# A one-hot sort in place of scattered rows, and router features made in the gating stage

**Profiler page.** One profiled execution on the slowest core, in us unless ns is written; L12 is line 12 of the kernel. 1 busy time (PEld: TensorE's weight loads), 2 busy tenths in 40 slices (PEclk: granted clock), 3 DMA queues, 4 the chain that ended last, 5 costly groups with the idle time before them and its releaser, 6 DMA issues. The chain is left out here.

```text
span 962.3 us, 17630 instructions
## 1 busy us (share of the span) xinstructions
PE 743.5 (77%) x6185; PEld 515.8 (54%) x6185; DVE 581.9 (60%) x1267; ACT 382.8 (40%) x698; POOL 363.2 (38%) x338
## 2 busy tenths in 40 slices
PE   6927379977999999469999957434009999999991
PEld 5516235553333333237777736333008999999991
DVE  2275847767955655739999945654534555555553
ACT  0323224435445544347777734312124333333330
POOL 5020502331333333326666640367761333333331
PEclk9869579977999999779999979655558999999996
DMA  9310033300000000035444400300341101110107
GB/s 268 91 51 24 0 38 46 46 7 1 0 2 1 0 1 1 1 55 72 61 70 63 70 14 1 126 21 27 107 139 34 29 24 29 25 28 25 26 14 136
DMA packets 134737, 42.67 MB, mean 44 GB/s; under 512 B 119022, under 2 KB 130414, under 8 KB 134638
## 3 DMA queue, kind: packets, MB, share of 16 engines
q1 hardware_dynamic: 123950, 34.29, 18.8%
q0 software_dynamic: 4608, 4.79, 1.5%
q10 hardware_dynamic: 6096, 2.47, 1.0%
HBM read 22.05 MB, written 7.96 MB: 31 GB/s over the span
## 5 line engine op out<-in xcount | busy, mean ns | idle before, releaser
L1354 POOL DMA_INDIRECT outs<-x_yg,x_yid x80 | 76.6, 957 | 150.6 <-DVE x_yg L1452 138.4
L1414 PE MATMUL PS<-w,x_hid 128*128 x960 | 125.9, 270 | 0.0
L1368 ACT ACTIVATE x_sil<-PS 128x512 f32<-128x512 f32 x120 | 71.6, 597 | 132.6 <-PE PS L1400 132.6
L1414 PEld LDWEIGHTS PS<-w,x_hid 128*128 128x128 f32 x960 | 119.4, 191 | 3.6
L1399 PE MATMUL PS<-x_xs,whi 128*128 128x256 f16 x440 | 104.6, 276 | 1.0 <-DVE x_xs L1441 1.0
L1400 PE MATMUL PS<-x_xs,wlo 128*128 128x256 f16 x440 | 104.2, 275 | 0.0
L1460 DVE TENSOR_TENSOR x_hid<-x_sil,PS 128x512 f32<-128x512 f32 x80 | 55.0, 688 | 68.1 <-ACT x_sil L1368 68.1
L1840 POOL TENSOR_TENSOR d_hwo<-d_tq,d_wb 128x512 f32<-128x512 f32 (+1 forms) x40 | 50.6, 1264 | 119.2 <-DVE d_tq L1717 67.1
L1717 DVE TENSOR_TENSOR d_tq<-d_sil,PS 128x512 f32<-128x512 f32 (+2 forms) x88 | 60.1, 684 | 55.9 <-ACT d_sil L1794 55.7
L1794 ACT ACTIVATE d_sil<-PS 128x512 f32<-128x512 f32 (+2 forms) x88 | 52.5, 598 | 74.9 <-PE PS L1540 73.8
L1152 POOL DMA_INDIRECT rows<-ROW,r_pos x64 | 68.6, 1072 | 26.4 <-issue 18.6
(11 more groups left out here) (318 smaller groups left out, 1595.5 us busy)
## 6 DMA issues: line engine op xcount, KB each, us to landing
KB<-in_w SPq DMA_DIRECT2D x8, 704.0 KB, 5.3
KB<-e_kq SPq DMA_DIRECT2D x72, 64.0 KB, 2.8
VBE<-e_vs SPq DMA_DIRECT2D x36, 128.0 KB, 3.7
IM<-in_x SPq DMA_DIRECT2D x8, 512.0 KB, 11.6
x_xt<-rows SPq DMA_DIRECT2D x41, 66.0 KB, 2.0
KB<-c_kq SPq DMA_DIRECT2D x64, 32.0 KB, 2.1
KB<-outs SPq DMA_DIRECT2D x8, 256.0 KB, 5.0
w<-in_w SPq DMA_DIRECT2D x1, 1536.0 KB, 6.8
```

The lines of the kernel that those rows point to most:

```text
L1354: nc.gpsimd.indirect_dma_start(out=out_dram, out_offset=bass.IndirectOffsetOnAxis(ap=yid[:, a, b:b + 1], axis=0), in_=yg[:, a, b, :], in_o ...
L1368: nc.scalar.activation(sil[:, q % PAIRS], PS[:, 2 * (q % PAIRS), :], ACT.Silu, scale=1.0 / WSCALE).then_inc(sil_ok, 1)
L1414: last = nc.tensor.matmul(PS[:, outputs(n), b * C:(b + 1) * C], hid_t[0:rows, q % PAIRS, v * ETOK + b * P:v * ETOK + (b + 1) * P], w2[0:ro ...
```

**Starting point.**

- time, median of 3 runs: 964.51 us (962.52 to 964.55)
- the profiled execution's own time: 964.09 us
- its span in the trace: 962.3 us
- busy in the span: TensorE, VectorE, ScalarE, GpSimd: 743.5, 581.9, 382.8, 363.2 us
- gating, first matmul: 566.16 us
- experts, first transpose of a tile: 722.58 us
- last scatter of the experts (begins): 944.04 us
- 680 to 700 us: TensorE, VectorE, GpSimd busy: 0.00, 8.25, 16.04 us
- 900 to 920 us: TensorE, VectorE, GpSimd busy: 20.00, 10.66, 7.66 us
- a GpSimd addition of 128x256 f32 in the attention: 0.73 us

**Task.**

```python
# h: (64, 64, 64), so 4,096 tokens of 64 channels
def _L1_attn_ref(...):                  # its end
    out = (out - mu) * rsqrt(var + LN_EPS) * ln_gamma + ln_beta      # per head, (tokens, 8 heads, 32)
    out = out * (1.0 - LAMBDA_INIT)
    gates = x @ Wg + bg
    out = out * sigmoid(gates)
    return out @ Wout + bout
def _L1_ffn_ref(x, router_w, w1, w2, w3):   # 8 experts, the best 2 of each token, hidden width 682
    flat = x.reshape(-1, C)
    probs = softmax(flat @ router_w.T)
    topk_probs, topk_idx = top_k(probs, 2)
    topk_probs = topk_probs / (sum(topk_probs) + 1e-09)
    gates = einsum('nk,nke->ne', topk_probs, one_hot(topk_idx, 8))
    h = silu(einsum('nc,ehc->neh', flat, w1)) * einsum('nc,ehc->neh', flat, w3)
    return einsum('ne,nec->nc', gates, einsum('neh,ech->nec', h, w2))
# the last two of the steps
h = h + _L1_attn_ref(_layernorm(h), ...)
h = h + _L1_ffn_ref(_layernorm(h), ...)
```

**Patch.** The router of layer 1 and its row scatter are gone. In the gating, each group's sum H is centred, normalised and stored once, in token order, as a row of 64 channels; its logits are made there too, in two f16 halves, and the eight experts' raw weights arrive and are multiplied by 64 there. In the new sort stage the choice of experts runs on all 32 tiles at once; a position is split into a high and a low part (position = 128 hi + lo), both are compared with a row of numbers to one-hot matrices in f16, and 64 matmuls add up, for each of the 10,240 places, which partition and which tile it takes (64 pairs of tile and rank). GpSimd makes the low halves of the weights and then gathers the rows of the first eight tiles. In the experts stage GpSimd gathers the row tile n + 8 behind the scatter of tile n. The experts' outputs are scattered without weights, which are applied to both results at the end, the first by VectorE, the second by GpSimd. The gating's product of the heads with their scale (`normalise`) is on VectorE, as before. The diff, cut to its core:

```diff
-        XD = nc.dram_tensor("rows", (NE * REGION + SPARE, RW_), F32, kind="Internal").ap()
-        YD = nc.dram_tensor("outs", (2 * NTOK + (NET + 2) * ETOK, C), F32, kind="Internal").ap()
+        XD = nc.dram_tensor("rows", (NTOK, C), F32, kind="Internal").ap()
+        YD = nc.dram_tensor("outs", (2 * NTOK + NET * ETOK, C), F32, kind="Internal").ap()
...
+        def sort(xt):
+
+
+
+            NP, CH = 2 * NT, 8
+            NCH = NP // CH
...
+                    def pick():
+
+                        step(red(mx[:], LG[:], op=ALU.max, axis=AX.X))
+                        tt(sh[:], LG[:], bc(mx[:], NE), ALU.subtract).then_inc(shift_ok, 1)
+                        dve.wait_ge(shift_ok, 1)
+                        step(stt(out=w[:], in0=sh[:], scalar=0.0, in1=over(k("first"), NT), op0=ALU.is_equal, op1=ALU.mult))
+                        step(red(wm[:], w[:], op=ALU.max, axis=AX.X))
+                        step(tt(one1[:], w[:], bc(wm[:], NE), ALU.is_equal))
+                        step(stt(out=sh2[:], in0=one1[:], scalar=-1e30, in1=sh[:], op0=ALU.mult, op1=ALU.add))
+                        red(m2[:], sh2[:], op=ALU.max, axis=AX.X).then_inc(m2_ok, 1)
+                        dve.wait_ge(m2_ok, 1)
+                        step(tt(w[:], sh2[:], bc(m2[:], NE), ALU.is_equal))
+                        step(tt(w[:], w[:], over(k("first"), NT), ALU.mult))
+                        step(red(wm[:], w[:], op=ALU.max, axis=AX.X))
+                        step(tt(one2[:], w[:], bc(wm[:], NE), ALU.is_equal))
+                        tt(both[:], one1[:], one2[:], ALU.add).then_inc(both_ok, 1)
+
+                    def counts():
+                        dve.wait_ge(both_ok, 1)
+                        with nc.allow_low_precision(reason="counts up to 32 are whole numbers in f16"):
+                            red(by_group[:], both[:].rearrange("p (g k) e -> p g e k", k=GT), op=ALU.add, axis=AX.X).then_inc(group_ok, 1)
+                            dve.wait_ge(group_ok, 1)
+                            red(inc[:], by_group[:].rearrange("p g e -> p e g"), op=ALU.add, axis=AX.X).then_inc(inc_ok, 1)
+
+                    def regions():
+
+                        cnt = PS[:, TOT, 0:NE]
+                        dve.wait_ge(total_mm, 1)
+                        step(ts(tl[:], cnt, ETOK / 2 - 0.5, 1.0 / ETOK, ALU.add, ALU.mult))
+                        step(ts(tl[:], tl[:], 8388608.0, None, ALU.add))
+                        step(ts(tl[:], tl[:], -8388608.0, float(ETOK), ALU.add, ALU.mult))
+                        step(tt(low_e[:], k("upto").rearrange("p (a b) -> p a b", b=NE), over(tl[:], NE), ALU.mult))
+                        step(red(end[:], low_e[:], op=ALU.add, axis=AX.X))
+                        step(tt(begin[:], end[:], tl[:], ALU.subtract))
+
+                    def positions():
+                        dve.wait_ge(pos_mm, 1)
+                        step(tt(full[:], PS[:, POS, 0:NT * NE].rearrange("p (t e) -> p t e", e=NE), over(begin[:], NT), ALU.add))
+                        for i, one in enumerate((one1, one2)):
+                            step(tt(tmp[:], one[:], full[:], ALU.mult))
+                            step(red(pos[:, i * NT:(i + 1) * NT], tmp[:], op=ALU.add, axis=AX.X))
+                        step(ts(hi_f[:], pos[:], -(P / 2 - 0.5), 1.0 / P, ALU.add, ALU.mult))
+                        step(ts(hi_f[:], hi_f[:], 12582912.0, None, ALU.add))
+                        step(ts(hi_f[:], hi_f[:], -12582912.0, None, ALU.add))
+                        nc.vector.tensor_copy(hi[:], hi_f[:])
+                        step(stt(out=lo[:], in0=hi_f[:], scalar=-float(P), in1=pos[:], op0=ALU.mult, op1=ALU.add))
+
+                    def columns(c):
+                        b, at = c % 2, slice(c * CH, (c + 1) * CH)
+                        if c == 0:
+                            dve.wait_ge(iota_ok, 1)
+                            dve.wait_ge(pair_ok, 1)
+                        if c >= 2:
+                            dve.wait_ge(hot_mm, c - 1)
+                        tt(is_hi[:, b], iota[:, 0:NS], over(hi[:, at], NS), ALU.is_equal).then_inc(hi_ok, 1)
+                        tt(is_lo[:, b], iota[:], over(lo[:, at], P), ALU.is_equal).then_inc(lo_ok, 1)
+                        dve.wait_ge(hi_ok, c + 1)
+                        tt(what[:, b, 1], is_hi[:, b], over(pair[:, at], NS), ALU.mult).then_inc(pair_mult_ok, 1)
+
+                    def rows():
+
+                        p_of, pair_of = PS[:, INV, 0:NS], PS[:, INV, NS:2 * NS]
+                        dve.wait_ge(hot_mm, NCH)
+                        stt(out=none[:], in0=pair_of, scalar=0.0, in1=k("dump"), op0=ALU.is_equal, op1=ALU.mult)
+                        ts(rank2[:], pair_of, NT + 0.5, -float(NTOK), ALU.is_ge, ALU.mult)
+                        step(nc.vector.tensor_copy(at_row[:], p_of))
+                        step(stt(out=at_row[:], in0=pair_of, scalar=float(P), in1=at_row[:], op0=ALU.mult, op1=ALU.add))
+                        step(stt(out=go_row[:], in0=at_row[:], scalar=-float(P), in1=none[:], op0=ALU.add, op1=ALU.add))
+                        step(stt(out=at_row[:], in0=at_row[:], scalar=-float(P), in1=rank2[:], op0=ALU.add, op1=ALU.add))
+                        step(ts(at_row[:], at_row[:], 0.0, None, ALU.max))
+                        nc.vector.tensor_copy(ATROW[:], at_row[:]).then_inc(gather_ok, 1)
+                        nc.vector.tensor_copy(GOROW[:], go_row[:]).then_inc(gather_ok, 1)
...
+
+                    pick()
+                    counts()
+                    regions()
+                    positions()
+                    for c in range(NCH):
+                        columns(c)
+                    rows()
+                    experts_of_tiles()
+                    shares()
 
...
+                    def partitions(c):
+
+                        b = c % 2
+                        act.wait_ge(hi_ok, c + 1)
+                        if c >= 2:
+                            act.wait_ge(hot_mm, c - 1)
+                        nc.scalar.activation(what[:, b, 0], is_hi[:, b], ACT.Copy, scale=k("partition")).then_inc(p_mult_ok, 1)
+
...
+                    def invert(c):
+                        b = c % 2
+                        pe.wait_ge(lo_ok, c + 1)
+                        pe.wait_ge(pair_mult_ok, c + 1)
+                        pe.wait_ge(p_mult_ok, c + 1)
+                        for j in range(CH):
+                            last = nc.tensor.matmul(PS[:, INV, 0:2 * NS].rearrange("p (w s) -> p w s", s=NS), is_lo[:, b, :, j], what[:, b, :, :, j],
+                                                    start=(c == 0 and j == 0), stop=(c == NCH - 1 and j == CH - 1))
+                        last.then_inc(hot_mm, 1)
+
+                    place()
+                    for c in range(NCH):
...
+                    def low(e):
+                        pool.wait_ge(whi_ok, e + 1)
+                        nc.gpsimd.tensor_tensor(wlo[:, wexp[e]], raw1(e), whi[:, wexp[e]], ALU.subtract).then_inc(wlo_ok, 1)
+
+                    nc.gpsimd.tensor_copy(pair[:], k("pair")).then_inc(pair_ok, 1)
+                    nc.gpsimd.tensor_copy(iota[:], bc(k("iota"), CH)).then_inc(iota_ok, 1)
+                    for e in range(NE):
+                        low(e)
...
+                    pool.wait_ge(gather_ok, 2)
+                    for n in range(xt.shape[1]):
+                        gather(xt, n)
+                    pool.wait_ge(pair_ok, 1)
+                    pool.wait_ge(iota_ok, 1)
+                    pool.wait_ge(wlo_ok, NE)
+
+        def gather(xt, n):
+
+            a = n % xt.shape[1]
+            for b in range(2):
+                nc.gpsimd.indirect_dma_start(
+                    out=xt[:, a, b, :], out_offset=None, in_=XD,
+                    in_offset=bass.IndirectOffsetOnAxis(ap=ATROW[:, 2 * n + b:2 * n + b + 1], axis=0)).then_inc(X_IN[a], 16)
+
+        def raw1(e):
+
+            if e < 5:
+                return KB[:].rearrange("p a s l -> p (a s l)")[:, e * W1C:(e + 1) * W1C]
+            return VBE[:].rearrange("p a b t e -> p (a b t e)")[:, (e - 5) * W1C:(e - 4) * W1C]
...
@@ -1352,8 +1234,14 @@
                         pool.wait_ge(yg_ok, n + 1 + PRIME)
                         for b in range(2):
                             nc.gpsimd.indirect_dma_start(
-                                out=out_dram, out_offset=bass.IndirectOffsetOnAxis(ap=yid[:, a, b:b + 1], axis=0),
+                                out=YD, out_offset=bass.IndirectOffsetOnAxis(ap=GOROW[:, 2 * n + b:2 * n + b + 1], axis=0),
                                 in_=yg[:, a, b, :], in_offset=None).then_inc(y_out[a], 16)
+                        if n + UN < NET:
+                            gather(xt, n + UN)
+                    for c in range(NC):
+                        pool.wait_ge(y_in[c], 32)
+                        nc.gpsimd.tensor_tensor(y12[:, 1, part[c]], y12[:, 1, part[c]], bc(WT2[:, 1, part[c]], C), ALU.mult).then_inc(y_mult, 1)
```

(144 more changed lines are left out.)

502 lines of the change are left out of this document (143 added, 359 removed).

**Effect.** Change in run time: -2.8%.

The changed kernel takes 936.84 us, the median of 4 runs (932.14 to 944.90); the kernel before took 964.53 us in 4 runs. The ratio is 0.972, with an interval of 0.965 to 0.980. The profiled execution took 934.23 us, with a span of 932.4 us.

What follows compares the result with a forecast made beforehand. Between gating and experts one chain, ending in GpSimd's 64 scatters, was taken to bind, then a full TensorE. 964.5 less 31.5 gained before the experts, plus 2 given back, made 935 us, range 925 to 948.

Steps and rivals of the forecast that it cites:

- The start of the experts: End of the sort stage: experts start near 691 us instead of 722.58, a gain of 31 to 32 us.
- the old wait between gating and experts: Kernel before, 609.99 to 722.58 us: 112 us, its end filled by GpSimd issuing 64 scatters until 717.8.
- The gating: Eight groups near 7.2 us each on VectorE, 58, plus some 9 for the drain; ends near 633, 23 us later.
- The scaling of 1,408 columns: In the gating, VectorE's weight scaling for each group of four tiles: at most 1.6 us.
- The choosing, counts and positions: Start of the sort: choosing about 6 us on 256 elements at 0.42 us, counts, regions and positions 6.
- GpSimd's subtractions: In the sort, eight low halves of the weights, about 3.1 us each, ending a little sooner than the 36 us sort.
- The one-hot blocks: In the sort, eight blocks of 640, 1,024 and 640 elements, near 2.6 us each at VectorE's rate, 21 us.
- The gathers: After the low halves, 16 gathers at 1.26 us on GpSimd, 20 us, all inside the stage before the experts.
- the barrier: Between the gathers and the start of the experts: 2 us.
- The scatters stretched to over 2 us: Kernel before, ahead of the experts: some of 64 scatters stretched to 2.3 us by the weight traffic beside them.
- The way to the other side: Experts: gathers of 2.3 us make a tile 7.6 us instead of 5.4, ending near 1000 us; slower given 0.05.
- The end: Final weighting adds a product and an addition, 1.5 us; larger constants perhaps 0.5 us.

**Why the prediction was right, and where its steps were not.**

**The time.** 935 us was forecast, in a range of 925 to 948, and 936.84 measured. Faster was right. The start of the experts was forecast at 691 us and came at 690.85, but that was luck: two errors, of 18.4 and 16.5 us and of opposite sign, nearly cancelled in the sum.

**The cause of the gain.** The prediction put the old wait between gating and experts on GpSimd's 64 scatters alone. That was half of it. In the kernel before, two chains ended together: the scatters at 717.8 us, and the loads of the experts' weights through two buffers with their splits into a high and a low half, whose last step on VectorE ended at 715.7:

```profile
714.11 1.62 DVE L1268 SCALAR_TENSOR_TENSOR wlo<-KB,whi 128x1408 f16<-128x1408 f32 x1 [2.28 <-ACT whi L1262]
```

In the kernel before with 32 scatters in place of 64, the time was 961.32 us; with only two experts' weights loaded, 963.70; with both, 942.04, against 965.5 for the kernel beside them. The main cause of the measured 28 us is that the change removes both chains at once: it scatters no rows ahead of the experts, and it loads the raw weights in the gating, where their eight low halves can be made under the sort. From the end of the gating to the first transpose there were 112.6 us and are 58.8.

**The gating.** It was forecast to take 23 us more, as VectorE's 7.2 us for each of eight groups and 9 us for the end. The stage grew from 43.8 to 62.8 us, by 19. The scaling of 1,408 columns took 0.89 us, not up to 1.6, so that VectorE was busy for 47.5 us and not 58. It was idle for 15 us and not 9, more than half of that at the end, where the last groups follow one another 3.2 us apart in a chain of transposes, high half, low half and logits. The mechanism was right and the size 4 us off.

**The choosing, counts and positions, forecast at 12 us.** This step failed: it took 30.4 us. The prediction treated GpSimd's subtractions as hidden because they end before VectorE's path does, and they do end before it, at 659.4 us against 662.8. (The 3.1 us that it gave each of them is not what 0.73 us for 256 elements comes to in plain proportion, 4.0 us; they took 2.8 to 3.0.) But eight VectorE passes of 0.17 to 0.42 us each waited until GpSimd's running subtraction of some 2.9 us had ended (a pass on 8 elements took 2.77 us), and a ninth waited for a copy. With the low halves made by VectorE after the sort, and none by GpSimd, none of the eight was stretched, the part took 12.0 us as forecast, and the kernel 926.64 us. With GpSimd's subtractions cut in eight pieces of 0.62 us, those of 256 elements took 0.62 to 0.65 us in place of 2.5 to 3.0. In the trace of after the products and sums of two SBUF operands (2.46 to 2.96 us) and the small scalings (1.32 and 2.77) waited, a reduction of 256 elements stayed at 0.42 us, and so did one of 64 at 0.22. Why some kinds of pass wait and others do not was not shown.

**The one-hot blocks, forecast at 21 us by VectorE's rate.** They took 20.4 us, so the size was right for a wrong reason. VectorE works through the f16 comparisons faster than its passes in the kernel before let one expect, 1.66 us a block and not 2.6. What sets the 2.33 us of a block is TensorE, whose granted clock was 0.50 from 640 to 680 us: eight matmuls of 160 columns take 2.3 us, 18.7 us for the 64.

**The gathers, forecast at 20 us inside the stage and 2 behind.** This step failed too, by 16.5 us on the good side. From the first gather to the first transpose of the experts only 5.5 us passed. The stage's end does not wait for all gathers to have run; each tile has its own semaphore, and the experts began when four of the sixteen had ended on GpSimd. Still, the end of the stage did not come at once: it came 3 us after VectorE's last pass, in three traces just as the fifth gather began (at 690.63, 689.64 and 690.65 us, the first transpose at 690.85, 689.86 and 690.87). That points to GpSimd, as the author reads it, but no run tried it. No row stood behind the 2 us for the barrier; from the gating to the sort, 0.36 us passed between the end of ScalarE's copy of the logits (632.03 us) and VectorE's first pass (632.39). These 16.5 us made up for most of the 18.4 lost in the choosing, counts and positions.

**The scatters stretched to over 2 us.** The prediction blamed the weight traffic. With six of the eight weight loads left out of the kernel before, one scatter still took 2.20 us and seven took 1.23, beside VectorE's eight splits, and the time was 0.998 of the old one (0.995 to 1.001). Here, as in the choosing, VectorE passes with two inputs from SBUF run beside work on GpSimd, and this time GpSimd is delayed (0.96 us without a split beside it).

**The way to the other side.** The prediction named gathers of 2.3 us, which would have made GpSimd the limit of the experts and the kernel slower, near 1000 us. In the experts they took 0.96 to 0.99 us, and four transfers with their pauses fit in 5.13 us of a 5.38 us tile. How thin that margin is was shown by a fifth transfer per tile in the changed kernel: 954.21 us in place of 936.84.

**The end.** Forecast were 1.5 us for one more product and sum; the stretch from the last copy of outputs to the end grew by 2.5, and three of VectorE's sums took 1.41 us instead of 0.69 while GpSimd multiplied beside them. The half microsecond for larger constants can't be told from the 3 us by which the first stage varies between runs.

**What to carry to other kernels.**

Before a long wait is put on the engine that ends it, ask what ends next: here either of two chains could be cut alone for 2 to 4 us, and both together for 23. Work moved to GpSimd is not free merely because it ends early: if VectorE has a chain of short dependent passes beside it, each pass can wait until a GpSimd instruction ends, here 2.5 to 3.0 us for a pass of 0.42. So such work belongs beside passes that were not held here (reductions at 0.42 us, one that read from PSUM at 0.17), or into a stage where VectorE has no such chain. A prefetch whose consumer waits on a semaphore of its own need not end with the stage that issues it: here the experts began after four of sixteen gathers.

**What the runs showed of the hardware that was not expected.**

A VectorE pass of 8 elements took 2.77 us, and one of 256 elements 2.96, beside a GpSimd subtraction of 1,408 columns; reductions (0.42 us on 256 elements) and a pass on 8 elements that read from PSUM (0.17) were not held. In the other direction VectorE's splits, 1.62 us each, held GpSimd's indirect transfers only in part: where several splits ran in a row, the first transfer beside them took 1.7 to 2.2 us and the following 1.23, where they take 0.95 alone. The gathers of the changed kernel did the same (2.02, then 1.23 us) beside the eight subtractions when VectorE made the low halves. So VectorE's passes waited to the end of GpSimd's instruction, while a transfer of 1.23 us was delayed by 0.28, far less than a whole split of 1.62.

The four runs of the changed kernel spread from 932 to 945 us, and the longer ones had the lower mean granted clock (0.877 and 0.875 at 934 and 932 us, 0.869 and 0.865 at 939 and 945). The same stretch of two profiled runs shows where such a difference can lie. Here is the changed kernel, and then the one with GpSimd's subtractions cut in pieces, whose code is the same up to the sort (busy us of PE, PEld, DVE, ACT, POOL, then the granted clock):

```profile
90.00:117.00 27.00, 10.58 (x113) 8.57 (x114) 20.30 (x45) 6.00 (x12) 8.19 (x6) 0.79 0.00 1
```

```profile
90.00:117.00 27.00, 20.71 (x132) 17.62 (x129) 12.24 (x21) 4.88 (x12) 0.00 (x0) 0.50 0.00 1
```

In the second run the granted clock was 0.50 over the whole stretch and in the first 0.79, and TensorE was busy for 20.7 us with 132 matmuls, where the first has 10.6 us with 113. GpSimd's next work, which waits for VectorE, came at 107.9 us in the first run and at 117.7 in the second, and the gating began at 579.3 us instead of 569.1. It then took the same time as in the other. Why the granted clock was 0.50 there in one run and 0.79 in the other is open; it was not tried.
